# A four-layer transformer kernel on one core: layer norms of the middle layers moved to ScalarE, denominators of the second attention in one burst

## The chip, the cores and the metric

The kernel runs on one core of a Trainium2 chip. The metric is the device time of one execution in microseconds, of which the median of several runs is given. A core has TensorE (PE, matrix products; PEld are its weight loads), VectorE (DVE), ScalarE (ACT), GpSimd (POOL) and SyncE (SP, which issues transfers). They run their own instruction streams and meet through semaphores.

## What is computed

Four residual layers over x of shape 4 x 1024 x 128, float32, each behind a layer norm without parameters:

```python
x = x + attention(layernorm(x))          # causal, 16 heads of 8, rotary positions
x = x + mixture(layernorm(x))            # 8 experts of width 32, top 2, silu-gated
x = x + linear_attention(layernorm(x))   # over the 4 batch rows, 16 heads
x = x + routed_mlp(layernorm(x))         # one of 7 experts of width 512, and a shared one

# linear_attention: q, k through relu, weighted by sin and cos of the position
z = 1.0 / maximum(einsum('blhd,bhd->blh', q_, k_.sum(axis=1)), 1e-3)
attn = einsum('blhd,bhmd,blh->blhm', q_, einsum('bshd,bshm->bhmd', k_, v), z)
```

The sequence of the linear attention is the axis of 4, so for each of 1024 positions it mixes 4 rows.

## The kernel before, in words

Five functions run one behind the other, each a block that all engines leave together: `project_and_rotate` and `attend` (first attention), `middle_layers` (output projection of the first attention, the mixture, the linear attention, and norm and router logits of the last layer), `order_tokens` (sorts tokens by expert, shared expert) and `routed_experts`. The change lies in `middle_layers` alone (lines 832 to 1472) and in what it leaves for the later ones: `Y4`, the normed rows of the last layer, and `YT4`, their transposes.

`middle_layers` works in eight chunks (CH) of four tiles of 128 rows (B = 4; one tile of each batch row). It is a pipeline by hand: in turn i, `turn(a, b, c, d)` handles chunk a = i + 2 (end of the first attention, first norm), b = i + 1 (mixture), c = i (linear attention) and d = i - 1 (its output projection, third norm, router logits). Turns run from i = -2 to 8; in `each_turn` (line 905) turns 2 to 5 are a hardware loop (`Fori`), the others are written out. Turns 1 to 5 hold all four chunks. Each engine has a `turn` of its own (POOL line 1007, DVE 1168, ACT 1274, PE 1427) that fixes the order of its work; an engine that waits holds up all that stands behind in its list.

The steps that matter:

- A norm of kind k (0: y for the mixture, 1: z for the linear attention, 2: z4, of the oldest chunk, for the router): DVE `moments` (statistics), POOL `power` (variance to the power -1/2, lines 961 and 963), DVE `normalize` (line 1063, four operations, one per tile), then PE transposes (lines 1319, 1362, 1417) into the PSUM banks Ta and Tb, and ACT copies them out (1225, 1247, 1263).
- For z4 ACT makes three copies: the transposes to `yT4` for the router (1263), again to `YT4` (1266), and the rows to `Y4` (1267).
- Mixture: PE `logits1` (1326), DVE `compare` (1077 to 1086) and `choose`, ACT `tanh`, PE `up` four times (1332), ACT `silu_u` (1230), DVE `gated` (1115), POOL `weigh` (986), PE transposes (1344) and `down` (1354).
- Linear attention: PE `project_qkv` three times (1371), ACT `copy_qkv` (1257) adds the bias; per shift l = 0 to 3 a product of all keys with the queries of row l (`product`, DVE line 1128 for l = 0 and 2, POOL line 977 for 1 and 3, two buffers `prod`), PE `scores` (1380) and PE `denominators` (1390), which put 32 columns each into a partition quarter of `S_DN`; DVE `weigh_values` (1137), POOL `sum_up` (1003, 1005), DVE `invert` (1142, 1144), PE `spread_inverse` (1399), DVE `divide2` (1150), PE `project3` (1408).
- A float32 product of TensorE shows as two records, so the 16 denominator products of a chunk are 32 records.

## Time and profile before

| | us |
|---|---|
| median of 3 runs | 987.19 (984.94 to 990.9) |
| the profiled execution | 982.27 |
| its span, first to last instruction | 980.5 |
| middle layers within the span | about 505 to 750 |

| engine | busy us | share of the span |
|---|---|---|
| PE | 851.4 | 87% |
| DVE | 686.9 | 70% |
| ACT | 472.9 | 48% |
| POOL | 394.0 | 40% |

The page also shows the granted clock of TensorE, 0.932 of full speed over the span. A busy share is a mean over stages with different limits, and a row of the timeline gives start, duration, engine, line and tiles of merged instructions, with the idle time before them and what ended it in brackets.

### The profile page before, as it was taken

How to read it: one execution, taken by the hardware profiler on the slowest of the kernel's cores; microseconds unless marked ns; L12 is line 12 of the kernel's file. 1: busy time of each engine (PE TensorE's matmuls, PEld its weight loads, DVE VectorE, ACT ScalarE, POOL GpSimd, SP SyncE). 2: the span in 40 equal slices, each digit the busy share in tenths (PEclk: the TensorE clock that was granted, in tenths of full speed). 3: DMA queues.
4: the chain of work that ended last, by engine and by line, in shares of the span. 5: the costliest groups of instructions: out<-in, count | busy, mean ns of one | idle time of the engine just before them, and what ended most of it. 6: DMA issues, size and time to landing. Idle time of an engine off the chain costs nothing. (4 is left out here: it accounts for less than half of the span.)

```text
span 980.5 us, 19688 instructions
## 1 busy us (share of the span) xinstructions
PE 851.4 (87%) x7050; PEld 453.1 (46%) x7050; DVE 686.9 (70%) x1188; ACT 472.9 (48%) x954; POOL 394.0 (40%) x585
## 2 busy tenths in 40 slices
PE   4764699999999999999846899999986999799995
PEld 2431133333333333333214677766663566466663
DVE  6996889989999999999015777777754533255553
ACT  2332078888888888888941222222312222122221
POOL 4464022232222222322213665656641570266663
PEclk9786589999999999999986999999986999999998
DMA  4498112122222222200032000000003820222220
GB/s 142 145 242 257 20 45 41 42 44 41 53 42 59 45 44 46 42 9 10 9 72 54 22 22 22 22 21 0 1 1 105 279 76 21 60 56 61 59 59 7
DMA packets 51829, 58.84 MB, mean 60 GB/s; under 512 B 11810, under 2 KB 32938, under 8 KB 51684
## 3 DMA queue, kind: packets, MB, share of 16 engines
q1 hardware_dynamic: 45108, 47.41, 18.8%
q0 software_dynamic: 3456, 6.34, 2.2%
q10 hardware_dynamic: 3184, 4.00, 1.4%
q8 instruction: 52, 0.85, 0.4%
q14 instruction: 29, 0.24, 0.1%
HBM read 36.19 MB, written 24.84 MB: 62 GB/s over the span
## 5 line engine op out<-in xcount | busy, mean ns | idle before, releaser
L584 DVE TENSOR_REDUCE b_mx<-b_mb 128x2 f32<-128x1024 f32 (+2 forms) x288 | 336.8, 1220 | 36.5 <-PE b_mb L723 32.9
L688 ACT ACTIVATE b_probs<-b_st 128x512 f32<-128x512 f32 (+1 forms) x512 | 262.8, 573 | 77.8 <-PE b_st L742 75.0
L762 PE MATMUL b_acc<-b_probs,b_Vq 128*32 128x256 f32 (+1 forms) x2560 | 180.4, 370 | 8.1 <-ACT b_raw L672 6.5
L648 POOL TENSOR_SCALAR_AFFINE_SELECT b_probs<-b_probs 128x512 f32<-128x512 f32 x128 | 80.3, 634 | 210.3 <-ACT b_probs L688 190.4
L723 PE MATMUL b_mb<-b_KS,b_QS 48*128 48x128 bf16 (+3 forms) x1152 | 119.0, 288 | 22.2 <-DVE b_mx L584 12.0
L742 PE MATMUL b_st<-b_QS,b_KS 51*128 51x512 bf16 (+3 forms) x768 | 125.0, 331 | 0.8 <-ACT b_probs L684 0.4
L762 PEld LDWEIGHTS b_acc<-b_probs,b_Vq 128*32 128x32 f32 x2560 | 56.7, 109 | 82.6 <-issue 50.0
L723 PEld LDWEIGHTS b_mb<-b_KS,b_QS 48*128 48x128 bf16 x1152 | 42.4, 97 | 112.6 <-issue 61.3
L742 PEld LDWEIGHTS b_st<-b_QS,b_KS 51*128 51x128 bf16 x768 | 42.7, 95 | 61.8 <-ACT b_probs L688 34.8
L1895 DVE TENSOR_TENSOR e_h<-e_sg,e_pU 128x512 f32<-128x512 f32 x38 | 26.1, 688 | 47.7 <-PE e_pU L1857 47.7
L1874 ACT ACTIVATE e_sg<-e_pG 128x512 f32<-128x512 f32 x38 | 22.7, 597 | 75.0 <-PE e_pG L1855 75.0
L684 ACT ACTIVATE b_probs<-b_st 128x256 f32<-128x256 f32 (+1 forms) x128 | 53.9, 489 | 10.0 <-PE b_st L742 9.6
L1810 POOL DMA_INDIRECT out<-e_ro,e_xin x38 | 38.4, 1009 | 39.8 <-DVE e_ro L1884 39.8
L1589 ACT ACTIVATE d_sg<-d_pG 128x512 f32<-128x512 f32 x32 | 19.0, 597 | 60.6 <-PE d_pG L1602 57.5
L717 PE MATMUL b_mb<-b_mask,b_ident 128*128 128x512 bf16 x128 | 41.8, 411 | 4.2 <-DVE b_mx L584 4.0
L1801 POOL DMA_INDIRECT e_base<-without_routed,e_xin x38 | 38.9, 1025 | 12.9 <-issue 11.3
L1841 PEld LDWEIGHTS e_pO<-WD,e_hT 128*128 128x128 f32 x304 | 37.1, 192 | 12.1 <-issue 12.1
L1841 PE MATMUL e_pO<-WD,e_hT 128*128 x304 | 40.2, 276 | 0.9 <-DVE e_hT L1890 0.9
L1575 POOL DMA_INDIRECT sorted_in<-y,slots x32 | 30.9, 966 | 24.1 <-DVE slots L1722 14.6
L1644 DVE TENSOR_TENSOR d_hid<-d_sg,d_pU 128x512 f32<-128x512 f32 x32 | 21.8, 685 | 26.5 <-PE d_pU L1603 26.5
L629 POOL TENSOR_TENSOR b_res<-b_zeros,b_best 128x32 f32<-128x32 f32 x16 | 4.0, 251 | 90.4 <-DVE b_best L592 49.3
L1855 PE MATMUL e_pG<-WG,e_xT 128*128 x76 | 39.9, 608 | 0.0
(206 smaller groups left out, 1403.5 us busy)
## 6 DMA issues: line engine op xcount, KB each, us to landing
q_stacks<-a_parts SPq DMA_DIRECT2D x24, 256.0 KB, 3.3
k_stacks<-a_parts SPq DMA_DIRECT2D x24, 256.0 KB, 3.8
b_QS<-q_stacks SPq DMA_DIRECT2D x32, 192.0 KB, 3.6
b_KS<-k_stacks SPq DMA_DIRECT2D x32, 192.0 KB, 4.5
sorted_in<-in_pads SPq DMA_DIRECT2D x1, 2470.0 KB, 10.0
e_xin<-sorted_in SPq DMA_DIRECT2D x38, 65.0 KB, 1.9
attended<-b_raw SPq DMA_DIRECT2D x64, 36.0 KB
without_routed<-x SPq DMA_DIRECT2D x8, 256.0 KB, 2.3
```

The source lines that it names most:

```text
L584: dve.tensor_reduce(out, bank[:].rearrange("q e (b k) -> q e b k", b=many), AX.X, ALU.max) \
L648: gp.affine_select(out=diag, in_=diag, compare_op=ALU.is_ge, fill=0.0, base=0, pattern=[[0, 4], [1, P]], channel_multiplier=-1).then_inc(s ...
L684: act.activation(out[:, e::2, 512 - w:512], st[n % SBANKS][:, 0:2 * w].rearrange("q (p k) -> q p k", p=2), ACT.Exp, scale=QSCALE).then_inc ...
L688: act.activation(out[:, 2 * ps[0] + e, 512 - w:512], st[n % SBANKS][:, 0:w], ACT.Exp, scale=QSCALE).then_inc(s_exp, 1)
L717: pe.matmul(bank[:, e, :], identb[:], maskb[:].rearrange("p a b -> p (a b)"), start=True, stop=False)
L723: ins = pe.matmul(bank[:, e, at:at + w], QS[q % STACKS][rows, p, P * i:P * i + P], KS[q % STACKS][rows, p, k0:k0 + w], start=not masked, s ...
L742: ins = pe.matmul(st[n % SBANKS][:, at:at + w], KS[u % STACKS][rows, p, P * j:P * j + P], QS[u % STACKS][rows, p, 512 * c + 512 - w:512 * ...
L762: ins = pe.matmul(acc[32 * n:32 * n + 32, a:b], Vq[u % 2][:, j, n, :], probs[g % PBUFS][:, n, a:b], start=(j == 0 and h == 0), stop=(j == ...
L1801: gp.indirect_dma_start(out=base[t % BBUFS][:, :], out_offset=None, in_=BASE, in_offset=number(t), bounds_check=TOKENS - 1, oob_is_err=Fal ...
L1810: gp.indirect_dma_start(out=out.rearrange("b s d -> (b s) d"), out_offset=number(t), in_=ro[t % 2][:, :], in_offset=None, bounds_check=TOK ...
L1841: ins = pe.matmul(pO[:, 0:D], hT[t % 2][:, c, :], WD[:, bass.ds(e, 1), c, :].rearrange("p e n -> p (e n)"), start=(c == 0), stop=(c == HC ...
L1855: pe.matmul(pG[t % 2][:], xT[t % 2][:], WG[:, bass.ds(e, 1), :].rearrange("p e n -> p (e n)"), start=True, stop=True).then_inc(s_g, 1)
```

## The change

- `normalize` moves from VectorE to ScalarE. VectorE makes `shift` = -mean x rs for the four tiles in one small operation (`make_shift`), in the place where its four operations stood; ScalarE computes rs * x + shift per tile, with scale and bias as per-partition operands. In ScalarE's list the norm of c stands behind `copy_y`, that of d behind the first `copy_qkv` and ahead of `tanh`, that of a last.
- The third norm writes its rows straight into `Y4`; the transposes are taken from there and copied once, into `YT4`, from which `logits2` reads. Two of ScalarE's three copies go, and the tiles `z4` and `yT4`.
- `prod` has four buffers instead of two, and `denominators` is one burst behind `scores(c, 2)`: for each s the four products of l = 0 to 3 go to four column tiles. The products no longer wait for the denominators of the same chunk.
- `product(c, 2)` on VectorE stands ahead of `weigh_values(c, 1)`, `product(c, 3)` on GpSimd ahead of `sum_up(c, 0)`; `copy_z` on ScalarE behind `silu_u(b, 0)`.
- All turns are written out, SyncE's loop over the chunks too, in the same order.

The diff, cut to its core:

```diff
+        shift = [sb(f"shift{k}", [P, B]) for k in range(3)]
...
         qkv = sb("qkv", [P, 3, B, P])
-        prod = [sb(f"prod{i}", [P, B, P]) for i in range(2)]
+        prod = [sb(f"prod{i}", [P, B, P]) for i in range(B)]
...
         nsum, dn, at = sb("nsum", [P, B, P]), sb("dn", [P, P]), sb("at", [P, B, P])
-        z4, yT4 = sb("z4", [P, B, D]), sb("yT4", [P, B, P])
...
-        s_st, s_mv, s_pw, s_nm = [[sem(f"{n}{k}") for k in range(3)] for n in ("stats_done", "meanvar_done",
-                                                                             "pow_steps", "normalized")]
+        s_st, s_mv, s_pw, s_sh, s_nm = [[sem(f"{n}{k}") for k in range(3)] for n in (
+            "stats_done", "meanvar_done", "pow_steps", "shifted", "normalized")]
...
         s_yt, s_zt, s_y4t, s_swt = sem("yT_copied"), sem("zT_copied"), sem("yT4_copied"), sem("swT_copied")
-        s_kept = sem("y4_kept")
...
         s_xb, s_pj, s_qk = sem("xb_done"), sem("qkv_made"), sem("qkv_copied")
-        s_pr = [sem(f"prod{i}_done") for i in range(2)]
+        s_pr = [sem(f"prod{i}_done") for i in range(B)]
...
+        def y4(c, b):
...
+            return Y4[:, c * B + b, 0:D]
...
-            for i in range(-2, 2):
-                at_turn(i)
-            with eng.Fori(2, CH - 2) as i:
-                turn(i + 2, i + 1, i, i - 1)
-            for i in range(CH - 2, CH + 1):
+            for i in range(-2, CH + 1):
...
                 sp.wait_ge(s_rd, 32)
-                with sp.Fori(1, CH) as c:
+                for c in range(1, CH):
...
                     gp.wait_ge(s_mv[k], c + 1)
+                    reached(gp, s_nm[k], c)
...
                         gp.wait_ge(s_qk, c * 3 + 2)
-                    reached(gp, s_dp, c * 4 + l - 1)
-                    gp.tensor_tensor(prod[1][:], qkv[:, 1, :, :], qkv[:, 0, l, :].unsqueeze(1).broadcast_to([P, B, P]),
-                                     ALU.mult).then_inc(s_pr[1], 1)
+                        reached(gp, s_dp, c)
+                    gp.tensor_tensor(prod[l][:], qkv[:, 1, :, :], qkv[:, 0, l, :].unsqueeze(1).broadcast_to([P, B, P]),
+                                     ALU.mult).then_inc(s_pr[l], 1)
...
                     if c is not None:
+                        product(c, 3)
                         sum_up(c, 0)
-                        product(c, 3)
...
-                def normalize(c, k):
+                def make_shift(c, k):
                     _, mv, rs = LN[k]
-                    src, dst = xtile(c), (y, z, z4)[k]
...
                     dve.wait_ge(s_pw[k], c * 2 + 2)
-                    reached(dve, (s_t1, s_t2, s_t3)[k], c)
-                    if k == 2:
-                        reached(dve, s_kept, c)
-                    for b in range(B):
-                        ins = dve.tensor_scalar(dst[:, b, :], src(b), mv[:, b, 0:1], rs[:, b:b + 1],
-                                                ALU.subtract, ALU.mult)
-                    ins.then_inc(s_nm[k], 1)
+                    reached(dve, s_nm[k], c)
+                    dve.scalar_tensor_tensor(out=shift[k][:], in0=mv[:, :, 0], scalar=-1.0, in1=rs[:], op0=ALU.mult,
+                                             op1=ALU.mult).then_inc(s_sh[k], 1)
...
                         dve.wait_ge(s_qk, c * 3 + 2)
-                    reached(dve, s_dp, c * 4 + l - 1)
-                    dve.tensor_tensor(prod[0][:], qkv[:, 1, :, :],
+                        reached(dve, s_dp, c)
+                    dve.tensor_tensor(prod[l][:], qkv[:, 1, :, :],
                                       qkv[:, 0, l, :].unsqueeze(1).broadcast_to([P, B, P]),
-                                      ALU.mult).then_inc(s_pr[0], 1)
+                                      ALU.mult).then_inc(s_pr[l], 1)
...
                 def invert(c):
-                    dve.wait_ge(s_dp, c * 4 + 4)
+                    dve.wait_ge(s_dp, c + 1)
...
                     if c is not None:
-                        normalize(c, 1)
+                        make_shift(c, 1)
...
                     if d is not None:
-                        normalize(d, 2)
+                        make_shift(d, 2)
...
                     if c is not None:
+                        product(c, 2)
                         weigh_values(c, 1)
-                        product(c, 2)
...
                     if a is not None:
-                        normalize(a, 0)
+                        make_shift(a, 0)
...
+                def normalize(c, k):
+                    rs, dst = LN[k][2], (lambda c, b: y[:, b, :], lambda c, b: z[:, b, :], y4)[k]
+                    act.wait_ge(s_sh[k], c + 1)
+                    reached(act, (s_t1, s_t2, s_t3)[k], c)
+                    for b in range(B):
+                        ins = act.activation(dst(c, b), X[:, TPB * b + c, :], ACT.Identity,
+                                             bias=shift[k][:, b:b + 1], scale=rs[:, b:b + 1])
+                    ins.then_inc(s_nm[k], 1)
...
                         for s_prod in s_pr:
-                            reached(act, s_prod, c * 2)
+                            reached(act, s_prod, c)
...
                     act.wait_ge(s_t3, c + 1)
-                    reached(act, s_l2, c)
-                    act.activation(yT4[:], Ta[:], ACT.Copy).then_inc(s_y4t, 1)
...
-                def keep_y4(c):
                     act.activation(YT4[:, bass.ts(c, B), :], Ta[:], ACT.Copy).then_inc(s_y4t, 1)
-                    act.activation(Y4[:, bass.ts(c, B), 0:D], z4[:], ACT.Copy).then_inc(s_kept, 1)
...
                     if c is not None:
-                        copy_z(c)
+                        normalize(c, 1)
...
                     if c is not None:
+                        copy_z(c)
                         copy_qkv(c, 0)
+                    if d is not None:
+                        normalize(d, 2)
...
                         copy_y4(d)
-                        keep_y4(d)
...
                         copy_hidden(b, 1)
+                    if a is not None:
+                        normalize(a, 0)
...
                     else:
-                        reached(pe, s_y4t, 2 * c - 2)
+                        reached(pe, s_y4t, c - 1)
...
                 def scores(c, l):
-                    pe.wait_ge(s_pr[l % 2], c * 2 + l // 2 + 1)
+                    pe.wait_ge(s_pr[l], c + 1)
...
                     for s in range(B):
-                        ins = pe.matmul(A[(l + 1) % 2][:, s, :], sums[:, abs(l - s), :], prod[l % 2][:, s, :],
+                        ins = pe.matmul(A[(l + 1) % 2][:, s, :], sums[:, abs(l - s), :], prod[l][:, s, :],
...
-                def denominators(c, l):
...
-                    if l == 0:
-                        reached(pe, s_lg, c + 2, CH)
-                        reached(pe, s_lg2, c)
+                def denominators(c):
...
+                    reached(pe, s_lg, c + 2, CH)
+                    reached(pe, s_lg2, c)
+                    pe.wait_ge(s_pr[3], c + 1)
                     for s in range(B):
-                        ins = pe.matmul(S_DN[32 * l:32 * l + 32, :], heads[:, abs(l - s), :], prod[l % 2][:, s, :],
-                                        start=(s == 0), stop=(s == B - 1))
+                        for l in range(B):
+                            ins = pe.matmul(S_DN[32 * l:32 * l + 32, :], heads[:, abs(l - s), :], prod[l][:, s, :],
+                                            start=(s == 0), stop=(s == B - 1))
...
                     if isinstance(c, int) and c == CH - 1:
-                        pe.wait_ge(s_y4t, 2 * c)
+                        pe.wait_ge(s_y4t, c)
                     for b in range(B):
-                        ins = pe.transpose(Ta[:, b, :], z4[:, b, :], ident[:])
+                        ins = pe.transpose(Ta[:, b, :], y4(c, b), ident[:])
...
                 def logits2(c):
-                    pe.wait_ge(s_y4t, c * 2 + 1)
+                    pe.wait_ge(s_y4t, c + 1)
...
                     for b in range(B):
-                        ins = pe.matmul(S_LG2[:, b * 8:b * 8 + 8], yT4[:, b, :], router[:], start=True, stop=True)
+                        ins = pe.matmul(S_LG2[:, b * 8:b * 8 + 8], YT4[:, c * B + b, :], router[:], start=True, stop=True)
...
                         scores(c, 1)
-                        denominators(c, 0)
-                        denominators(c, 1)
...
                         scores(c, 2)
-                        denominators(c, 2)
+                        denominators(c)
...
                         scores(c, 3)
-                        denominators(c, 3)
```

## Rows read from the trace of the kernel before

**Rows 1.** Busy by stretch: from:to, length, PE, PEld, DVE, ACT, POOL, clock, DMA, GB/s.

```profile
564.50:589.90 25.40, 23.39 (x154) 17.42 (x154) 20.06 (x65) 7.26 (x16) 16.20 (x22) 1.00 0.08 22
...
615.20:640.40 25.20, 23.41 (x154) 17.44 (x154) 19.94 (x65) 7.15 (x15) 16.24 (x23) 1.00 0.07 21
...
640.40:666.60 26.20, 24.75 (x154) 18.57 (x154) 20.66 (x65) 7.16 (x15) 16.24 (x22) 0.93 0.07 20
```

**Rows 2.** Timeline of one turn, first half: start, us, engine, line, operation, tiles.

```profile
614.42 0.60 PE L1319 MATMUL c_Ta<-c_ident,c_y 128*128 128x128 f32 x4
...
615.80 1.06 PE L1326 MATMUL c_S<-c_gate,c_yT 128*128 128x8 f32 x8 [0.77 <-ACT c_yT L1225]
...
618.72 1.11 DVE L1063 TENSOR_SCALAR c_z<-x,c_mv,c_rs 128x128 f32 x4
...
619.96 0.65 PE L1362 MATMUL c_Tb<-c_ident,c_z 128*128 128x128 f32 x4 [0.39 <-DVE c_z L1063]
...
622.76 0.69 ACT L1257 ACTIVATE c_qkv<-c_A,c_bias 128x512 f32<-128x512 f32 x1 [1.15 <-PE c_A L1371]
...
622.76 0.19 DVE L1098 TENSOR_REDUCE c_hs<-c_th 128x4 f32<-128x32 f32 x1
...
623.41 1.12 DVE L1063 TENSOR_SCALAR c_z<-x,c_mv,c_rs 128x128 f32 x4 [0.24 <-POOL c_rs L963]
...
623.73 0.69 ACT L1257 ACTIVATE c_qkv<-c_A,c_bias 128x512 f32<-128x512 f32 x1
```

**Rows 3.** Timeline of the same turn, second half.

```profile
627.68 1.14 PE L1380 MATMUL c_A<-c_prod,c_sums 128*128 128x128 f32 x8
...
628.75 1.53 PE L1390 MATMUL c_S<-c_prod,c_heads 128*32 128x128 f32 x16
...
630.21 1.13 PE L1332 MATMUL c_UV<-c_Wuv,c_yT 128*128 128x512 f32 x2
...
634.08 1.06 PE L1380 MATMUL c_A<-c_prod,c_sums 128*128 128x128 f32 x8
...
635.06 1.06 PE L1390 MATMUL c_S<-c_prod,c_heads 128*32 128x128 f32 x8
...
635.26 0.69 DVE L1137 TENSOR_TENSOR c_av<-c_A,c_qkv 128x512 f32<-128x512 f32 x1 [1.04 <-PE c_A L1380]
...
636.16 0.29 DVE L1142 TENSOR_SCALAR c_dn<-c_S 128x128 f32<-128x128 f32 x1 [0.21 <-PE c_S L1390]
...
637.36 2.14 DVE L1063 TENSOR_SCALAR c_y<-x,c_mv,c_rs 128x128 f32 x4
...
638.09 1.33 POOL L970 TENSOR_TENSOR c_attT<-c_num,c_den 128x512 f32<-128x512 f32 x1
```

**Rows 4.** ScalarE's groups by shape (busy, mean ns), and two neighbours of the timeline.

```profile
L1257 ACT ACTIVATE c_qkv<-c_A,c_bias 128x512 f32<-128x512 f32 x24 | 16.5, 687 | 12.7 <-PE c_A L1371 12.7
...
L1865 ACT ACTIVATE e_xT<-e_pX 128x128 f32<-128x128 f32 x38 | 10.5, 277 | 23.6 <-PE e_pX L1826 23.6
...
L1225 ACT ACTIVATE c_yT<-c_Ta 128x512 f32<-128x512 f32 x8 | 4.8, 597 | 56.6 <-PE c_Ta L1319 56.6
...
L1267 ACT ACTIVATE y<-c_z 128x512 f32 x4 | 2.6, 638 | 0.0
...
601.14 0.59 ACT L1263 ACTIVATE c_yT<-c_Ta 128x512 f32<-128x512 f32 x1
...
601.61 0.60 ACT L1266 ACTIVATE y4T<-c_Ta 128x512 f32 x1
```

**Rows 5.** Timeline of TensorE in the first attention: values in four column tiles.

```profile
133.01 0.42 PE L762 MATMUL b_acc<-b_probs,b_Vq 128*32 128x128 f32 x8
...
300.18 0.86 PE L762 MATMUL b_acc<-b_probs,b_Vq 128*32 128x256 f32 x16
```

**Rows 6.** Busy and clock by stretch around the start of another turn.

```profile
588.00:592.00 4.00, 2.50 (x17) 1.80 (x16) 3.66 (x14) 0.60 (x1) 1.00 (x3) 0.96 0.17 47
...
592.00:596.00 4.00, 4.00 (x14) 2.72 (x13) 3.23 (x10) 0.00 (x0) 0.85 (x1) 0.61 0.29 84
```

## The prediction

> **What bounds the kernel now.** The change touches only the middle layers, a pipeline of eight chunks in turns of about 25 us between 505 and 750 us of the span. I first read the busy times by stretch, cut from one copy of y's transposes to the next. In a full turn at full clock TensorE shows 23.4 of 25.2 us, VectorE 19.9, GpSimd 16.2 and ScalarE 7.2 [rows 1]. So TensorE looks like the bound and ScalarE has room. But a busy share says nothing of order, so I read the timeline of one clean turn next and give its times from the start of y's transposes (614.42).
>
> In the first half [rows 2] TensorE follows a chain through other engines: y's transposes at 0, the logits at +1.38, the routing compare on VectorE, and behind it z's norm at +4.30, which z's transposes await until +5.54. The first copy of the second attention's projections comes at +8.34, the norm of the oldest chunk (call it d's) at +8.99, the second copy from +9.31 to +10.00. In the second half [rows 3] TensorE runs without a gap: the second scores at +13.26, the last scores at +19.66, the last denominators at +20.64; the inverse starts at +21.74, y's next norm at +22.94, and it lasts 2.14, so the next transposes start at +25.2. The reader is to see two regimes: a chain of hops until the projections, TensorE's own queue after them.
>
> **Denominators.** They take slots of 1.46 (two steps, 628.75 to 630.21) and about 0.99 twice (635.06 to the inverse's release is 1.1, less latency), 3.44 us a turn [rows 3]. After the change 32 records run in one burst over four column tiles. No row shows this burst; the nearest are the first attention's values, in the same four tiles. Sixteen records of twice the columns took 0.86, eight of the same columns 0.42 [rows 5]. So the burst lies between 0.86 and 4 x 0.42 = 1.7; I take 1.0, nearer the first, since the second counts each group's latency. If the tiles did not overlap it would stay 3.4. Gain in TensorE's slots: 2.4 us a turn.
>
> Of this only 2.45 - 1.0 = 1.45 lies before the last scores; the fourth slot (0.99) held the inverse back, which now follows the last weighing of values (0.69) [rows 3].
>
> **The norms on ScalarE.** VectorE's four steps took 1.11 for z and 1.12 for d [rows 2], 2.14 for y, where one of four waited for GpSimd's 1.33 us product, which ended just before [rows 3]. ScalarE's price has no row with this shape and two per-partition operands. From the groups by shape [rows 4]: 128x128 from PSUM 0.277; SBUF as source adds 0.04 (638 against 597); a per-partition bias adds 0.09 (687 against 597), so bias and scale 0.18. One is 0.50. Neighbours overlap by 0.12 (a copy of 0.59 at 601.14, the next at 601.61). Four take 0.50 + 3 x 0.38 = 1.64. Without any price for the operands it would be 0.277 + 3 x 0.157 = 0.75, without overlap 2.0; I take 1.64, as the bias row is the same engine and function.
>
> The Trainium skill, ScalarE: Activation LUTs, "What ACT_TABLE_LOAD costs", states that each pointer operand adds about 93 ns and that neighbours overlap by about 93 ns; an estimate from its figures is 186 + 2 x 93 + 0.833 x 128 = 479 ns for one and 4 x 479 - 3 x 93 = 1637 ns for four. The bias row (90 ns) agrees; no row shows a scale operand. By the page the move lengthens a norm, so it speaks against the change.
>
> Each norm also gains a step on VectorE, the shift, at about 0.19 as the nearest small operation [rows 2], and a hop. So a norm costs 1.64 + 0.19 + 0.06 against 1.11: 0.8 more, except y's, which had the stall of 1.0 and breaks even.
>
> **The other parts.** The two ScalarE copies saved (0.6 and 0.64 [rows 4]) lay beside TensorE's scores: 0. If ScalarE were full they would be worth 1.2 a turn. Keeping all four products lets product 2 and 3 start without waiting for denominators: TensorE reaches their scores later than they are ready, 0. Product 3 ahead of the first summing on GpSimd delays that by 1.3; its taker, the third weighing of values, comes 2 us later: 0. Product 2 ahead of the second weighing delays it by at most 0.7, also covered by TensorE's slots until the last scores. The added waits of GpSimd's power and VectorE's shift on the previous norm are on work a turn old. SP's queue keeps its order. Writing the loop out: the written-out turn took 25.40, the looped 25.20 [rows 1], so 0, between -0.2 and +0.2 a turn.
>
> **What is queued behind the new norms.** Behind z's norm stand a silu, free until +11, and z's copy, which needs it anyway. Behind d's norm stand tanh, a silu and the second projection copy, which the first product and so the scores await: that is the price of the order. Behind y's stands the copy that needs it.
>
> **The sum for a full turn,** from y's transposes:
> z: shift at +4.30, norm +4.55 to +6.19, transposes +6.3 (was +5.54). First projection copy 2.80 later as before (619.96 to 622.76): +9.1 to +9.8. d's norm is ready by +8.5 and waits for ScalarE: +9.7 to +11.3. Then tanh and silu, 0.28 as before (623.45 to 623.73), and the second copy +11.6 to +12.3 (was +10.0). From there to the second scores it was 3.26; VectorE is free of d's norm now, but the product may wait for a GpSimd step at a port that the two share, as y's norm did (bounds: 0, and the 1.33 of such a step [rows 3]; taken as 0.4, as the step that is due there is a short one), so 3.1: +15.4 (was +13.26). To the last scores 6.40 - 2.45 + 1.0 = 4.95: +20.35 (was +19.66). Then 1.18 to the last weighing, 0.69, the inverse 1.25, shift with 0.2 of waiting for a GpSimd step, norm 1.64, hop 0.12: 20.35 + 1.18 + 0.69 + 1.25 + 0.4 + 1.64 + 0.12 = +25.6, against +25.2. So 0.35 more a turn: three norms on the path eat what the denominators give.
>
> The Trainium skill, GPSIMD Engine Reference, "1. Specifications", states that GpSimd's SBUF interfaces are shared with VectorE, contended by its two-port modes and by two SBUF inputs. y's 2.14 beside the 1.33 agrees; by it the norms leave the contention, while products and shifts stay in it.
>
> Five turns are full: 5 x 0.35 = 1.75. At the edges the first and the last chunk's norms are covered by nothing (+0.7 each); the first turn with attention has no d (its chain lacks one norm, about -1.3), and the last one lacks y's norm and gains its slots (-0.5 to -1): together between -1 and +1, taken as 0. Against the profiled execution, 982.27 with a span of 980.5, this is 984.0; that execution is 4.9 below the median of the runs shown, 987.19. On the median: 989.0.
>
> **The rivals.**
> 1. TensorE is the bound after all, or ScalarE's norms are as cheap as 0.75: for it speak 23.4 busy of 25.2. Against it, the hops of the first half. By slots, 2.4 x 7 turns = -17: 970. By the cheap norm, 3 x 0.9 x 6 = -16 from 989: 973. In between if y's broken stall is worth its full 1.0: about 979.
> 2. The clock. After a stretch in which TensorE was busy for 2.50 of 4 us, its granted clock was 0.61 in the next, so partly at 1.2 instead of 2.4 GHz [rows 6]; a turn with such a fall took 26.20 at 0.93, one without 25.20 [rows 1]. After the change TensorE idles 1.0 before y's transposes, 0.8 behind them and some 1.2 before z's, so the fall, seen in two turns before, could come in each of seven: 5 x 1.0 + 1.8 = +7: 994. It decides from three more turns on, as +1.8 + 3 passes 0.5%. Against it: those turns have slack exactly there.
> 3. The change does not do what it says: the four tiles run one after another. Then the burst costs 3.4, 2.4 more a turn on the path, x 7 = +17: 1006. The rows of the first attention speak against it.
>
> **How the numbers follow.** About 0.5%, 4.9 us, is what a measurement of this kernel can tell from no change. Forecast (within 982.3 to 992.1): 0.39. Rival 1: 0.30. Rival 2: 0.22. Rival 3 and anything like it (ScalarE's norm at 2.0, +1.1 a turn: 997): 0.09. So faster 0.30, same 0.39, slower 0.31; the likeliest time is 989.0, its own range 983 to 992. The range, with the bounds of norm and burst, reaches from the cheap norm's 973 to 998.
>
> **What would show it.** Turns (copy to copy of y's transposes) of 25.6, or 23 (rival 1); four ScalarE steps of about 0.50 with 0.38 between starts; the burst in about 1.0; z's transposes at +6.3 and the second projection copy ending at +12.3; the granted clock below 1 in more turns than two. Wrong would make it above all a norm on ScalarE much off 1.64, or an order in which d's norm does not hold the projection copy.

## The result, and the profile after

The changed kernel takes 975.94 us (median of 4 runs, 974.99 to 978.13) against 986.78 (4 runs, 984.94 to 990.9): a ratio of 0.9888, 95% interval 0.9851 to 0.9924. It is faster by 1.1%, where the forecast was no change at 989.0; the time lies inside the range given (973 to 998). The profiled execution took 975.01 with a span of 972.5, against 982.27 and 980.5. The span is 8.0 us shorter, the middle layers 8.3 (505.68 to 750.00 before, 505.96 to 742.00 after): 0.3 ahead of the first full turn, 5.8 in the five full turns, 2.2 behind them. PE shows 834.5 us busy instead of 851.4, DVE 663.4 instead of 686.9, ACT 502.1 instead of 472.9.

Busy by stretch in the changed kernel, cut from one start of y's transposes to the next, the last of five full turns (columns as in [rows 1]):

```profile
660.36:684.51 24.15, 21.21 (x154) 15.32 (x154) 16.87 (x56) 10.85 (x25) 15.78 (x22) 1.00 0.00 1
```

All five last 24.15 or 24.16, at a granted clock of 1.00. Before, the five took 25.33, 25.31, 25.21, 26.22 and 24.50, the second and the fourth at 0.93. The last is short although its clock is 1.00: GpSimd has no product for a next chunk there, and y's norm beside it takes 1.20 instead of 2.14. The mean is 25.31. The forecast said 25.6.

The timeline of the turn that starts at 587.90, answering to [rows 2, 3]:

```profile
587.90 0.66 PE L1322 MATMUL c_Ta<-c_ident,c_y 128*128 128x128 f32 x4 [0.55 <-ACT c_y L1223]
...
592.17 0.15 DVE L1060 SCALAR_TENSOR_TENSOR c_shift<-c_mv,c_rs 128x4 f32<-128x4 f32 x1
...
592.36 1.65 ACT L1223 ACTIVATE c_z<-x,c_shift,c_rs 128x128 f32<-128x128 f32 x4 [3.16 <-DVE c_shift L1060]
...
594.06 0.66 PE L1365 MATMUL c_Tb<-c_ident,c_z 128*128 128x128 f32 x4 [1.04 <-ACT c_z L1223]
...
596.56 0.69 ACT L1262 ACTIVATE c_qkv<-c_A,c_bias 128x512 f32<-128x512 f32 x1 [1.22 <-PE c_A L1374]
597.15 1.64 ACT L1223 ACTIVATE y<-x,c_shift,c_rs 128x128 f32<-128x128 f32 x4
...
599.07 1.25 ACT L1262 ACTIVATE c_qkv<-c_A,c_bias 128x512 f32<-128x512 f32 x2
...
599.77 0.93 DVE L1124 TENSOR_TENSOR c_prod<-c_qkv 128x512 f32<-128x512 f32 x1 [0.32 <-ACT c_qkv L1262]
600.11 1.73 POOL L978 TENSOR_TENSOR c_prod<-c_qkv 128x512 f32<-128x512 f32 x1
...
600.75 0.97 PEld L1383 LDWEIGHTS c_A<-c_prod,c_sums 128*128 128x128 f32 x8 [0.94 <-DVE c_prod L1124]
...
602.56 1.14 PE L1383 MATMUL c_A<-c_prod,c_sums 128*128 128x128 f32 x8
...
605.82 1.08 PE L1394 MATMUL c_S<-c_prod,c_heads 128*32 128x128 f32 x32
...
606.83 0.66 PE L1347 MATMUL c_Ta<-c_ident,c_sw 128*128 128x128 f32 x4
...
607.32 1.06 PE L1383 MATMUL c_A<-c_prod,c_sums 128*128 128x128 f32 x8
...
608.42 0.69 DVE L1133 TENSOR_TENSOR c_av<-c_A,c_qkv 128x512 f32<-128x512 f32 x1 [1.10 <-PE c_A L1383]
...
609.03 0.28 DVE L1138 TENSOR_SCALAR c_dn<-c_S 128x128 f32<-128x128 f32 x1
...
610.11 0.76 POOL L1004 TENSOR_TENSOR c_av<-c_av 128x256 f32<-128x256 f32 x1
610.21 0.10 DVE L1060 SCALAR_TENSOR_TENSOR c_shift<-c_mv,c_rs 128x4 f32<-128x4 f32 x1
...
610.35 1.65 ACT L1223 ACTIVATE c_y<-x,c_shift,c_rs 128x128 f32<-128x128 f32 x4 [2.23 <-DVE c_shift L1060]
...
612.06 0.66 PE L1322 MATMUL c_Ta<-c_ident,c_y 128*128 128x128 f32 x4 [0.55 <-ACT c_y L1223]
```

A norm takes 1.65 on ScalarE, the burst holds TensorE from 605.82 to 606.83, 1.01. Both prices were forecast (1.64, 1.0). Of ScalarE's groups y's norm answers to [rows 4]; one operation with bias and scale is 0.48 where 0.50 was worked out:

```profile
L1223 ACT ACTIVATE c_y<-x,c_shift,c_rs 128x128 f32<-128x128 f32 x32 | 13.2, 483 | 34.4 <-DVE c_shift L1060 34.4
```

The Trainium skill, ScalarE: Activation LUTs, "What ACT_TABLE_LOAD costs", states about 93 ns for each pointer operand and the same for the overlap of neighbours; the estimate from its figures was 479 ns for one and 1637 ns for four. The trace agrees (483 ns and 1.65 us), now for the scale operand too.

What missed is the walk between these prices:

| from y's transposes to | before | forecast | after |
|---|---|---|---|
| z's transposes | +5.54 | +6.3 | +6.16 |
| first projection copy | +8.34 | +9.1 | +8.66 |
| second scores | +13.26 | +15.4 | +14.66 |
| last scores | +19.66 | +20.35 | +19.42 |
| next y's transposes | +25.2 | +25.6 | +24.16 |

### The profile page after: what moved, and what is told of

Same layout as the page of the kernel before. It is cut to its first block and busy times, and to the rows that moved or that the text cites. A ratio compares the mean times of both kernels' runs of the same rounds, so it can differ in the third digit from the quotient of the medians.

```text
span 972.5 us, 19236 instructions
## 1 busy us (share of the span) xinstructions
PE 834.5 (86%) x7050; PEld 435.2 (45%) x7050; DVE 663.4 (68%) x1116; ACT 502.1 (52%) x1034; POOL 396.1 (41%) x585
## 5 line engine op out<-in xcount | busy, mean ns | idle before, releaser
L1645 DVE TENSOR_TENSOR d_hid<-d_sg,d_pU 128x512 f32<-128x512 f32 x32 | 21.8, 685 | 26.5 <-PE d_pU L1604 26.5
```

## The experiments

The theory: a turn is one chain, in which the burst takes slots off the second half and the three norms lengthen the first. Rivals: the gain is the written-out loop, y's norm leaving its stall, or the clock. The finest reading is a full turn of the profiled execution. Turns of one kernel differ by falls of the clock, by what y's norm or a shift meets on GpSimd, and in the last full turn by GpSimd's missing product; so turns at the same clock are compared, and medians and intervals stand beside them.

**The change in parts.** First only the loops written out, as in the diff. Then the kernel before with the second attention's part of the change alone. Then the changed kernel with that part put back:

```diff
 e2_den, on the kernel before (the reverse of it on the changed one is e3_norms)
-prod = [sb(f"prod{i}", [P, B, P]) for i in range(2)]
+prod = [sb(f"prod{i}", [P, B, P]) for i in range(B)]
...
-                        denominators(c, 0)
-                        denominators(c, 1)
...
                         scores(c, 2)
-                        denominators(c, 2)
+                        denominators(c)
...
                         scores(c, 3)
-                        denominators(c, 3)
```

> The kernel before with nothing changed but its turns, and SyncE's loop over the chunks, written out. Chain theory (a turn is bound by a chain of hops, and the gain of the change is what the four-tile burst of denominators takes off it): a turn stays at 25.2 to 25.3 us and the time at that of the kernel before, within 2 us. Rival (the gain of 10.8 us comes from writing the loop out, as the registers' waits or the loop's own branches stood in the hops): turns near 24.2 and a time near 977. Rival (clock): the two turns with a granted clock of 0.93 and 0.9x go, worth 1 to 2 us in all.

> The kernel before with the second attention's part of the change alone: four product buffers, one burst of denominators in four column tiles behind the third scores, products 2 and 3 earlier. Norms stay on VectorE, the three copies of the third norm and the loop stay. Chain theory: 1.45 us of denominator slots leave the stretch before the last scores and about 0.2 more the way to the inverse, and nothing is put back, so a turn falls from 25.2 to 23.3 to 23.7 and the time to 968 to 975, below the changed kernel's 975.9. Rival (the gain of the change came from y's norm leaving the stall beside GpSimd's product, 2.14 against 1.11, and the denominators were covered): a turn of 25.0 to 25.3, a time of 984 to 988.

> The changed kernel with the second attention's part put back as it was: two product buffers, denominators in four places, the old order of products. Norms on ScalarE, rows and transposes written once, turns written out. Chain theory: two of three norms cost 0.75 us more and y's breaks even, so a turn is 24.15 + 1.45 + 0.2 to 24.15 + 2.4, so 25.8 to 26.5, and the time 985 to 995, at or above the kernel before. Rival (the gain came from y's norm leaving the stall and from ScalarE's saved copies): a turn of 24.1 to 24.5, a time near 977.

Written out alone: 984.34, ratio 0.9974 (0.9952 to 0.9996), full turns at clock 1.00 of 25.23. So the loop is worth 0.4 to 4.7 us by the interval (1.1 by the medians) over the whole execution, and nothing in a turn. Denominators alone: 974.34, ratio 0.987 (0.9827 to 0.9912). The rest alone: 995.55, ratio 1.0088 (1.0058 to 1.0117), slower than before. A turn of each, norms first:

```profile
593.41:619.65 26.24, 23.71 (x155) 17.37 (x155) 16.63 (x56) 10.85 (x25) 16.11 (x23) 1.00 0.07 21
```

```profile
588.67:612.35 23.68, 22.05 (x154) 16.66 (x155) 19.72 (x65) 7.15 (x15) 15.40 (x22) 0.93 0.08 24
```

The norms cost 26.24 - 25.23 = 1.0 a turn (26.24 was within the 25.8 to 26.5 expected, the time just above its 985 to 995). Up to the second scores they cost 1.39 (+14.66 against +13.27 with the loops written out); behind the last scores y's norm gives 0.39 back (5.18 instead of 5.57), as it left the stall. On top of the norms the burst brings 26.24 - 24.15 = 2.1.

Alone, the burst brings about 1.5 in the turn shown, whose clock is 0.93, as in all five full turns of that kernel. Three of them took 23.66 to 23.72, two 24.20 and 24.62: in these two y's norm, still on VectorE, took 2.65 and 2.74 instead of 1.74 to 1.80. The whole gain is the denominators'; the three norms together are a loss.

**The overlap of the tiles.** The burst with its two loops exchanged:

```diff
-                    for s in range(B):
-                        for l in range(B):
+                    for l in range(B):
+                        for s in range(B):
```

> The changed kernel with the burst of denominators in the other order: all four products of one column tile behind each other, then the next tile, instead of one product for each of the four tiles in turn. Same 16 products, same place. If it is the overlap of the four tiles that makes the burst short (1.08 us recorded), the burst becomes 1.7 (four groups at 0.42) to 3.4 us and a turn 0.6 to 2.4 us longer than 24.15: a time of 980 to 994. Rival (a slot of few columns is short in any order, or the burst lies beside other work): burst near 1.1, or longer with a turn of 24.15 all the same; time 975 to 977.

989.59, ratio 1.0054 (1.0023 to 1.0086). Its timeline and a full turn:

```profile
609.11 2.46 PE L1394 MATMUL c_S<-c_prod,c_heads 128*32 128x128 f32 x32
```

```profile
591.19:616.87 25.68, 22.60 (x154) 16.71 (x154) 16.99 (x57) 10.84 (x25) 16.45 (x22) 1.00 0.07 21
```

The same 32 records take 2.46 instead of 1.08, and the turn 1.53 more; another turn at clock 1.00 took the same 25.68, three with a fall 26.07 to 26.32. So it is taking the four column tiles in turn that makes the burst short, and a microsecond of it is about a microsecond of the turn.

The Trainium skill, TensorE: Matmul & The Clock Gate, "Part 3: Packing small matmuls — row/col tiling", states that small products whose outputs lie in different quarters of the partitions run beside each other. The trace agrees for the four tiles in turn (1.08). With each tile's four products one behind the other, the same work took 2.46.

**Which norm costs.** z's and d's norms back on VectorE (d's written into `Y4`), then d's alone:

```diff
-                        make_shift(c, 1)
+                        normalize(c, 1)
...
-                        make_shift(d, 2)
+                        normalize(d, 2)
```

> The changed kernel with two of its three norms back on VectorE (z's and d's, four operations each, d's written straight into Y4); y's norm stays on ScalarE, the burst of denominators stays. Chain theory: each of z's and d's norms on ScalarE lengthens the chain (z's transposes at +6.15 instead of about +5.5; the K copy, held by d's norm, at +11.86 instead of about +10), so the second scores come at +13.3 to 14.1 instead of +14.65 and a turn takes 22.8 to 23.6 instead of 24.15: a time of 966 to 972. Rival (the norms on VectorE bring the fall of TensorE's clock behind y's transposes back, which the denominators alone had in all five full turns): 23.6 to 23.8 at a clock of 0.93, a time near 973. Rival (z's and d's norms were covered): 24.15 and 976.

> The changed kernel with d's norm alone back on VectorE (written straight into Y4); y's and z's norms stay on ScalarE. Chain theory: the K copy no longer stands behind 1.64 us of d's norm, so it ends near +10.3 instead of +11.86 and the second scores come at +13.1 to 13.6, with nothing else changed behind them: a turn of 22.6 to 23.1, a time of 963 to 969. Rival (VectorE is then the late one, as d's four operations of 1.11 us hold the mixture's weights, the first gating and with them the first product): 23.5 to 24.15, a time of 971 to 976. Clock: if it is the gap that z's norm on ScalarE leaves on TensorE that keeps the clock up, there is no fall here; if it is y's, there is none here nor with y's norm alone.

With y's norm alone on ScalarE: 969.28 (968.77 to 969.96), ratio 0.9817 (0.9775 to 0.9858). It is the first version of which every execution lies below all of the changed kernel's (974.99 to 978.13), though the intervals of the ratios just touch. With y's and z's: 973.54, ratio 0.9854 (0.9811 to 0.9898). Stretches of the first:

```profile
588.26:611.20 22.94, 20.89 (x155) 15.38 (x155) 18.83 (x62) 8.14 (x17) 16.36 (x23) 1.00 0.08 24
611.20:634.82 23.62, 22.08 (x154) 16.59 (x155) 18.93 (x62) 8.02 (x17) 16.35 (x23) 0.93 0.09 24
```

At the full clock a turn is 22.94, so z's and d's norms on ScalarE cost 24.15 - 22.94 = 1.2. The second scores come at +13.26, as before. A fall of the clock costs 23.62 - 22.94 = 0.68. Three of its five full turns have one.

In the second kernel four of five have one; the last, at clock 1.00, took 23.30. That missed the expected 22.6 to 23.1, and the time missed its 963 to 969. The stretch of that turn, and then two rows of its timeline:

```profile
661.59:684.89 23.30, 20.46 (x154) 15.45 (x155) 18.59 (x61) 9.55 (x21) 15.95 (x22) 1.00 0.00 1
```

```profile
682.40 0.73 POOL L1004 TENSOR_TENSOR c_av<-c_av 128x256 f32<-128x256 f32 x1
682.61 0.55 DVE L1060 SCALAR_TENSOR_TENSOR c_shift<-c_mv,c_rs 128x4 f32<-128x4 f32 x1
```

Its second scores come at +13.37, within what was expected (13.1 to 13.6): with d's norm back on VectorE they are 1.29 earlier than in the changed kernel, and with z's too (+13.26) only 0.11 more. So of the two d's norm, which holds the second copy, is the dear one. Of the 1.29 the turn shows 0.85, 0.43 having gone behind the last scores: the shift met a GpSimd step and took 0.55, the stall that the forecast had priced and that the changed kernel happened not to meet (610.11 and 610.21 above: 0.10).

**d's norm later.** All norms on ScalarE, d's behind the projection copies, its transposes behind the second scores; its logits and VectorE's copy of them move back too (cut here):

```diff
                     if d is not None:
-                        normalize(d, 2)
...
                         copy_qkv(c, 2)
+                        normalize(d, 2)
+                        silu_u(b, 2)
+                        copy_y4(d)
...
                         scores(c, 1)
+                        transpose3(d)
```

> The changed kernel, all three norms on ScalarE, but d's norm behind all three projection copies in ScalarE's list, its transposes behind the second scores on TensorE, its logits behind the last up-projection, and the copy of the logits on VectorE behind the second weighing. Chain theory (it is d's norm ahead of the K copy that costs, not the norm's length): K copy near +10.3, second scores near +13.1, d's transposes (0.66) now lie between them and the last scores, so a turn of 23.0 to 23.6: a time of 967 to 972. Rival (a chain through TensorE's own queue, in which the slot of d's transposes is only moved): 24.0 to 24.3 and 975 to 977.

978.54, ratio 0.9921 (0.9893 to 0.995): no better than the changed kernel, and above both expectations. Turns 24.18 at clock 0.93 (three), 25.85 at 0.87, one of 23.77 at 1.00, of which:

```profile
674.59 1.64 ACT L1223 ACTIVATE y<-x,c_shift,c_rs 128x128 f32<-128x128 f32 x4
...
676.12 0.37 ACT L1235 ACTIVATE c_su<-c_UV 128x256 f32<-128x256 f32 x1
...
676.52 0.42 DVE L1111 TENSOR_TENSOR c_sv<-c_su,c_UV 128x256 f32<-128x256 f32 x1 [0.90 <-ACT c_su L1235]
...
676.86 0.68 DVE L1133 TENSOR_TENSOR c_av<-c_A,c_qkv 128x512 f32<-128x512 f32 x1
...
677.46 0.73 DVE L1124 TENSOR_TENSOR c_prod<-c_qkv 128x512 f32<-128x512 f32 x1
```

The norm now holds the third silu, that holds the gating, and that the first weighing and product 2 on VectorE. The wait moved; 0.38 of the 0.55 to 1.15 expected is left at the full clock, and the falls take it back.

**The clock.** Two idle products ahead of y's transposes and two behind them, into unused columns of a bank, on the denominators-only kernel and then on the y-only one:

```diff
+                def fill():
+                    for _ in range(2):
+                        pe.matmul(S[:, 3, :], spread[:, 0, :], ident[:], start=True, stop=True)
...
                 def transpose1(c):
+                    fill()
                     pe.wait_ge(s_nm[0], c + 1)
...
                     ins.then_inc(s_t1, 1)
+                    fill()
```

> The denominators-only kernel of the second experiment with TensorE kept busy around y's transposes: two idle products of 128 columns into unused columns of a PSUM bank ahead of y's transposes and two behind them, nothing of the result changed. There the granted clock fell to its lower level 2 to 3 us behind the start of y's transposes in all five full turns (0.50 in a stretch of 592 to 594, after stretches in which TensorE was busy for 0.33 and 0.32 of 1 us). Clock theory (the fall follows TensorE's idling around y's transposes): no fall, a clock of 1.00 in the full turns, and a turn of 22.9 to 23.4 instead of 23.7, so a time of 968 to 973. Rival (the fall follows something else, such as the work just ahead, or the price of a fall is hidden): falls stay, or go with turns of 23.6 all the same, or the added slots lengthen the turn: 974 to 978.

> The kernel with y's norm alone on ScalarE, with TensorE kept busy around y's transposes by the same two idle products ahead of them and two behind. That kernel had turns of 22.95 at a clock of 1.00 (two) and of 23.62 at 0.93 (three). Clock theory (a fall costs 0.67 a turn, and TensorE's idling around y's transposes lets it come): five turns of 22.95 at 1.00, so 3 x 0.67 = 2.0 off 969.3: 966 to 968. Rival (what brings a fall lies elsewhere; the denominators-only kernel kept two falls in five with these products): falls in one to three turns, 968 to 970.

On the denominators-only kernel: 971.51 (ratio 0.9856, 0.9803 to 0.9908), against 974.34 not told apart by the intervals. Three of five full turns are now free of a fall, and two are not:

```profile
589.12:612.84 23.72, 23.02 (x163) 17.55 (x163) 19.79 (x65) 7.15 (x15) 15.13 (x22) 0.93 0.08 24
612.84:635.80 22.96, 21.75 (x162) 16.33 (x163) 19.84 (x65) 7.30 (x15) 16.59 (x23) 1.00 0.08 23
```

22.96 with y's norm on VectorE (it took 1.75 there), the copies and the loop kept, against 22.94 with it on ScalarE and both gone: in such a turn y's norm, the copies saved and the loop together are worth nothing, as forecast. In a turn where y's norm on VectorE meets GpSimd for longer they are worth more: in the same kernel it took 2.71 in a turn of 24.26 and 1.75 in the one of 23.72, both at 0.93. On the y-only kernel all five turns of the profiled execution last 22.94 to 22.96 at clock 1.00, and it took 966.3; but the median of five runs is 968.71, ratio 0.9833 (0.9802 to 0.9865), no different from 969.28 within the intervals, and in the rival's 968 to 970. That the filling gains time there isn't shown.

**Twice a norm.** The four operations run once into a spare tile and once into the right one, for y, z and d in turn:

```diff
+                    if k == 1:
+                        reached(act, s_nm[k], c)
+                        for b in range(B):
+                            act.activation(twice[:, b, :], X[:, TPB * b + c, :], ACT.Identity,
+                                           bias=shift[k][:, b:b + 1], scale=rs[:, b:b + 1])
```

> The changed kernel with y's norm on ScalarE made twice as long: its four operations run once into a spare tile and once into y, 8 operations at 0.38 between starts, 1.53 more. Chain theory (ScalarE's y norm stands alone between the shift and y's transposes): a turn of 24.15 + 1.53 = 25.7, a time 10 to 12 above 975.9. Rival (y's norm lies partly beside the spread of the inverse and the division, or TensorE has slack there): a turn of 24.2 to 25.2.

> The changed kernel with z's norm made twice as long in the same way, 1.53 more. Chain theory: z's transposes at +7.7 instead of +6.15 and everything behind them later, as TensorE waited 1.04 for them: a turn of 25.7, a time 10 to 12 above 975.9. Rival (the way from z to the second scores has slack, since z's and d's norms back on VectorE brought 1.20 a turn together of the 2.14 that the forecast charged them): a turn of 24.5 to 25.2.

> The changed kernel with d's norm made twice as long in the same way, 1.53 more ahead of tanh, a silu and the K copy. Chain theory: the K copy ends at +13.4 instead of +11.86, so the first product and the second scores are 1.53 later: a turn of 25.7. Rival (part of d's norm is covered: taking it off ScalarE brought 0.85 of its 1.64, 24.15 against a turn of 23.30 at full clock): a turn of 24.9 to 25.2.

One execution each: 1004.71, 997.53 and 997.97. Turns of 27.30 to 27.65 (y), 25.68 once and then 27.28 (z), 26.3 to 27.6 (d): 1.5 to 3.5 more than 24.15, where 1.53 was the most expected. With z, the stretch of a turn, then TensorE's microseconds around z's transposes (from:to, length, busy, records, clock, DMA, GB/s):

```profile
618.83:646.11 27.28, 22.80 (x154) 16.55 (x154) 16.88 (x56) 12.39 (x29) 16.43 (x23) 0.94 0.07 21
```

```profile
625.00:626.00 1.00, 0.00 (x0) 1.00 0.39 115
626.00:627.00 1.00, 0.48 (x4) 0.91 0.29 81
627.00:628.00 1.00, 1.00 (x6) 0.50 0.02 5
628.00:629.00 1.00, 1.00 (x7) 0.50 0.00 0
629.00:630.00 1.00, 1.00 (x3) 0.50 0.00 0
630.00:631.00 1.00, 1.00 (x3) 0.89 0.00 0
```

z's transposes come at +7.69, 1.53 later, as the chain says. TensorE waited 2.58 for them; then its clock falls to 0.50, its lower level of 1.2 GHz, for the projections, and the first copy comes 4.10 behind the transposes instead of 2.50. 1.53 + 1.60 is the whole 3.13. The turn of 25.68 had its fall earlier, right behind y's transposes, and lost nothing to it. For the other two norms the 1.53 also arrives whole where the chain says: from the last scores to y's next transposes 6.27 instead of 4.74 with y's (turn at 601.04), the second copy at +12.70 instead of +11.17 with d's (turn at 646.01). So each norm is on the path in full, and what comes on top stands beside falls of the clock. The rival of slack has fallen.

## Why the prediction was wrong

**What held.** The prices: norm 1.64 (1.65), burst 1.0 (1.01), shift 0.19 (0.10 to 0.16 in the full turns), y's norm breaking even beside the burst at the full clock. So did the mechanism: z's norm delays the projections, d's holds the second copy, the burst shortens the second half. Rival 3 has fallen with the rows of the burst. Rival 1's times (970, 973) were not met: TensorE's slots were not the bound, since the norms' 1.0 a turn stays visible, and ScalarE's norm wasn't cheap. Its case "in between", 979 from y's stall alone, was nearer in time but not in cause: y's norm gave 0.39 a turn ahead of the old denominators and nothing beside the burst (22.96 against 22.94).

**The step that failed is "The sum for a full turn"**: +0.35 against a clean turn of before, measured 24.15 - 25.2 = -1.05. (Its terms add up to 25.63, so to 0.43 and not 0.35; that slip is small beside what follows.) The terms that were mis-sized are the hops, the time from one step of the chain to the next, all of them too long; together they make up the 1.44 between 25.6 and 24.16.

- Up to the second scores, 0.74 too long (15.4 against 14.66). Of it 0.14 was z's transposes, 0.30 the hop from them to the first projection copy, and 0.30 the hop from the end of the second copy to the second scores.

The first of these hops was taken over as 2.80 and measured as 2.50. Of the 0.30, 0.20 lies ahead of the projections, behind the first attention's output projection. Before, that one waited for VectorE's residual, which reads its bank and stood behind z's norm:

```profile
619.74 0.68 DVE L1155 TENSOR_TENSOR x<-c_xb,c_O 128x512 f32 x1
...
620.57 1.13 PE L1312 MATMUL c_O<-c_ow,c_attT 128*128 128x128 f32 x8
...
621.54 3.09 PE L1371 MATMUL c_A<-c_zT,c_Win 128*128 128x512 f32 x6
```

After, VectorE finished that residual at 592.92, well ahead of z's transposes (594.06). The output projection followed them in 0.49 instead of 0.61, the projections in 1.38 instead of 1.58.

The second hop was 3.26 before, taken as 3.1 and measured as 2.80. I had copied the 3.26, less VectorE's release from d's norm and plus 0.4 for a port, without seeing that TensorE's own queue filled it:

```profile
624.59 0.66 PE L1417 MATMUL c_Ta<-c_ident,c_z 128*128 128x128 f32 x4
...
624.88 0.69 DVE L1128 TENSOR_TENSOR c_prod<-c_qkv 128x512 f32<-128x512 f32 x1
...
625.08 1.06 PE L1332 MATMUL c_UV<-c_Wuv,c_yT 128*128 128x512 f32 x2
...
625.98 1.06 PE L1380 MATMUL c_A<-c_prod,c_sums 128*128 128x128 f32 x8
626.00 1.27 POOL L977 TENSOR_TENSOR c_prod<-c_qkv 128x512 f32<-128x512 f32 x1
```

The second copy ended at 624.42 [rows 2]. Then TensorE still had d's transposes and an up-projection to do, so the first scores started 1.56 behind the copy, though VectorE's product for them ended at 625.57. After the change d's transposes and the up-projection start at 598.84 and 599.51, ahead of the copy's end (599.76), as d's norm now stands ahead of that copy. The first scores wait for VectorE's product alone, 0.99 behind the copy. That product took 0.93 instead of 0.69 beside GpSimd's steps, so the 0.4 for the port was 0.24. GpSimd's product for the second scores was not the last wait in either kernel: it ended at 627.27 and 601.84, 0.41 and 0.72 ahead of them.

- From the second to the last scores 4.76 instead of 4.95, 0.19; the slots that left there were 1.63 (the last scores at +21.05 in the kernel with the norms alone, +19.42 here), not 1.45.
- From the last scores to the next transposes 4.74 instead of 5.25, 0.51. About 0.26 is the shift that I had let wait for a GpSimd step and that ran in 0.10; the rest is four terms of 0.06 to 0.08.

**The edges.** I took them as nought in all. The head nearly was: the first turn with attention took 23.75 instead of 25.06, the 1.3 forecast, and the stretch ahead of it 1.0 more. But the last turns gained 2.2. Two of them still have an attention chunk and lose slots as full turns do: from z's transposes to the last scores they take 1.04 and 1.76 less. The forecast had set 0.5 to 1 for this.

**The clock.** Rival 2 forecast falls in more turns, from TensorE's added idling. In the changed kernel's profiled execution none of five full turns has one, while the kernel before had two; the stretches just ahead of and behind these five do (clock 0.84 and 0.94; 0.96 and 0.97 before). So in the full turns of this execution the mechanism did not come in; with a norm twice as long every full turn of the three kernels had a fall. It may also be why the change as a whole (975.94) is not clearly slower than the denominators alone (974.34): at full clock the norms cost 1.2 a turn, but the denominators alone had a fall in each, worth about 0.76 where the filled kernel lets it be read (23.72 against 22.96), and y's long norm in two.

**Left open.** Why one turn has a fall and the next has none. In the y-only kernel the rows ahead of a turn without and of one with a fall are alike (TensorE alone, columns as above: the 4 us ahead of y's transposes, the 2 behind their start, and the 4 after these):

```profile
584.26:588.26 4.00, 3.15 (x26) 1.00 0.01 2
588.26:590.26 2.00, 1.31 (x10) 1.00 0.00 0
590.26:594.26 4.00, 3.69 (x20) 1.00 0.32 94
607.20:611.20 4.00, 3.15 (x27) 1.00 0.00 0
611.20:613.20 2.00, 1.31 (x10) 0.98 0.00 0
613.20:617.20 4.00, 4.00 (x15) 0.58 0.31 89
```

That the norms on ScalarE keep the clock up is not shown, and other profiled executions speak against it: with all three there, one full turn of five has a fall with the old denominators, three with the burst in the other order, four with d's norm later. Nor was it shown why the first projection copy follows the start of the projections in 1.12 instead of 1.22.

## What to carry to other kernels

A hop copied from the timeline of the old kernel holds the work and the waits of every engine that fed it: before adding it to a new chain, list what ended last inside it, and ask whether the change takes that away too. Where a change has two parts, price them apart: here one was worth 2.1 us a turn on top of the other, which cost 1.0, and the version that keeps the first and only the free third of the second (y's norm) takes 969.3 instead of 975.9. Small products for different column tiles want their tiles in turn, not one tile after the other.

## What was not expected of the hardware

- The order of 16 float32 products over four column tiles changes their time from 1.08 to 2.46, with the same operands and results.
- A wait of TensorE can cost its own length again: 1.53 more of it brought 3.13, as the clock stayed at 0.50 for more than 3 us behind it, just where the chain ran through TensorE. A fall behind y's transposes cost 0.68 with y's norm alone on ScalarE, 0.39 in the kernel with the old denominators (26.62 against 26.23), and nothing in the turn of 25.68.
- The same small operation of VectorE (128 x 4) beside the same GpSimd step took 0.10 in the changed kernel and 0.55 with d's norm back on VectorE, where it started 0.1 later against that step.
